# A selective scan whose last group splits its sum over n between TensorE and VectorE, and an out projection spread by token tile

**Profiler page.** One profiled execution on the slowest core, in us unless ns is written; L12 is line 12 of the kernel. 1 busy time (PEld: TensorE's weight loads), 2 busy tenths in 40 slices (PEclk: granted clock), 3 DMA queues, 4 the chain that ended last, 5 costly groups with the idle time before them and its releaser, 6 DMA issues. The chain is left out here.

```text
span 628.0 us, 6466 instructions; the slowest of 8 cores (622.3 to 628.0 us)
## 1 busy us (share of the span) xinstructions
PE 465.1 (74%) x1866; PEld 291.4 (46%) x1866; DVE 515.1 (82%) x1145; ACT 335.7 (53%) x546; POOL 407.2 (65%) x179
## 2 busy tenths in 40 slices
PE   2499799999899797996789987773777879350005
PEld 0376477775656454554465533333433435350003
DVE  4696754423899698999799999999999988499997
ACT  2322322225789899889789798875444421330002
POOL 0645533301999787897699997996999990097000
PEclk9999799998899798999799997995699999575557
DMA  7997613201532232236167367683243220000001
GB/s 213 323 325 212 200 46 97 68 1 52 184 85 84 84 80 71 79 118 191 21 230 241 95 203 238 203 250 117 73 148 112 97 68 0 1 1 1 1 1 67
DMA packets 25382, 73.47 MB, mean 117 GB/s; under 512 B 4019, under 2 KB 4659, under 8 KB 24260
## 3 DMA queue, kind: packets, MB, share of 16 engines
q1 hardware_dynamic: 25348, 73.07, 37.4%
HBM read 71.98 MB, written 1.08 MB: 116 GB/s over the span
## 5 line engine op out<-in xcount | busy, mean ns | idle before, releaser
L932 POOL TENSOR_TENSOR vy<-u_sb,bbc 128x1024 f32<-128x1024 f32 x128 | 302.1, 2397 | 69.6 <-DVE u_sb L1058 37.9
L1068 DVE TENSOR_TENSOR_SCAN hring<-bank_pair,vy 128x512 f32<-128x512 f32 x256 | 293.2, 1202 | 21.1 <-ACT bank_pair L774 9.6
L774 ACT ACTIVATE bank_pair<-dt_sb,alog 128x512 f32<-128x512 f32 x256 | 176.8, 691 | 67.4 <-DVE hring L1068 65.6
L497 PE MATMUL bank<-idn,hring 128*128 128x128 f32 x512 | 75.7, 295 | 55.6 <-DVE hring L1068 55.3
L497 PEld LDWEIGHTS bank<-idn,hring 128*128 128x128 f32 x512 | 61.5, 150 | 93.0 <-DVE hring L1068 87.0
L402 PE MATMUL bank<-hT_part,w_parts 128*128 128x512 f32 x384 | 98.7, 412 | 4.7 <-POOL hT_part L891 3.6
L511 PE MATMUL bank<-tmp,idn 128*128 128x512 f32 x192 | 95.4, 622 | 2.2 <-DVE zth L1087 2.2
L402 PEld LDWEIGHTS bank<-hT_part,w_parts 128*128 128x128 f32 x384 | 72.9, 192 | 27.8 <-issue 6.1
L884 POOL TENSOR_TENSOR w_parts<-wring,w_parts 128x1024 fp32r<-128x1024 f32 x16 | 38.5, 2415 | 55.3 <-DVE w_parts L1003 35.8
L750 ACT ACTIVATE tmp<-bank,ccm 128x512 f32<-128x512 f32 x96 | 65.0, 677 | 6.7 <-PE bank L497 6.7
L578 PE MATMUL bank<-wring,z_sb 128*128 128x512 f32 x128 | 58.9, 608 | 0.5 <-DVE z_sb L1107 0.5
(11 more groups left out here) (154 smaller groups left out, 542.0 us busy)
## 6 DMA issues: line engine op xcount, KB each, us to landing
wring<-in_w_in SPq DMA_DIRECT2D x32, 512.0 KB, 4.8
wring<-in_w_mod SPq DMA_DIRECT2D x32, 512.0 KB, 6.9
bbc<-b_rows SPq DMA_DIRECT2D x63, 256.0 KB, 4.2
dt_sb<-in_w_mod_cols SPq DMA_DIRECT2D x8, 1024.0 KB, 13.9
wring<-in_w_out SPq DMA_DIRECT2D x16, 512.0 KB, 3.5
vy<-in_x SPq DMA_DIRECT2D x4, 512.0 KB, 8.6
u_sb<-in_x SPq DMA_DIRECT2D x1, 1024.0 KB, 11.4
z_sb<-in_x_proj SPq DMA_DIRECT2D x1, 768.0 KB
```

The source lines that it names most:

```text
L497: mm = pe.transpose(ps[4 + tt][:, j * P:(j + 1) * P], hring[:, (GK * step + j) % HR, M0 + tt * P:M0 + (tt + 1) * P], idn[:])
L774: act.activation(ps[6 + i % 2][:], dt_sb[:, kt, :], ACT.Exp, scale=alog[:, kt, n:n + 1]).then_inc(s["da_ready"], 1)
L932: pool.tensor_tensor(vy[:, i % VR:i % VR + 2], u_sb[:, kt % UR:kt % UR + 2], b, ALU.mult).then_inc(s["v_ready"], 1)
L1068: dve.tensor_tensor_scan(hring[:, i % HR], ps[6 + i % 2][:], vslot(i), 0.0, ALU.mult, ALU.add).then_inc(s["scan_done"], 1)
```

**Starting point.**

| what | value |
|---|---|
| time, median of 3 runs | 630.33 us (628.35 to 632.29) |
| profiled execution: time | 629.96 us |
| profiled execution: span of the slowest core | 628.0 us |
| VectorE busy, share of the span | 515.1 us, 82% |
| TensorE busy | 465.1 us, 74% |
| GpSimd busy | 407.2 us, 65% |
| ScalarE busy | 335.7 us, 53% |
| 400 to 426 us: TensorE busy, granted clock | 18.64 us, 1.00 |
| 426 to 438 us: TensorE busy, granted clock | 4.70 us, 0.51 |
| 438 to 455 us: TensorE busy, granted clock | 12.10 us, 0.64 |
| 455 to 484 us: TensorE, VectorE, GpSimd busy, granted clock | 22.77, 29.00, 29.00 us, 1.00 |
| TensorE, one step's eight transposes (L497), at clock 1.00 | 1.09 us |
| TensorE, one step's sums over n (L511), at clock 1.00 | 1.88 us |
| TensorE, out projection of one kt, both token tiles (L578), at clock 1.00 | 3.60 us |

**Task.**

```python
def step(h, inp):                        # h: (batch, DIN=2048, N=16)
    x_t, dt_t, B_t, C_t = inp
    dA = jnp.exp(dt_t[..., None] * A)
    dBx = dt_t[..., None] * B_t[:, None, :] * x_t[..., None]
    h = dA * h + dBx
    y = jnp.einsum('bdn,bn->bd', h, C_t)
    return (h, y)
...
y = (ys + D_param[None, :, None] * xc) * jax.nn.silu(z)
return jnp.einsum('bdl,hd->blh', y, out_proj_w)
```

**Change tried.** The sums of the first seven steps of the last group (48 to 54) are made as in the other groups, by ScalarE and TensorE; then ScalarE copies the two part sums from PSUM to the SBUF tiles in which VectorE goes on from step 55. The out projection is issued by token tile and channel tile from a list: token tile 0 from step 50, token tile 1 from step 56 (its banks hold the part sums until then). The scratch of the floor of the gate rows moves from `tmp` to `xc_sb`, and its first piece waits for another semaphore.

```diff
-OUT_STEP = 4
+PE_SUMS = 55
+OUT_STEPS = ((50, 51, 53, 54, 55, 57, 58, 60, 60, 61, 62), (56, 56, 57, 57, 58, 59, 59, 60, 61, 61, 62))
...
 def out_units(step):
 
-    g, n = divmod(step, N)
-    return [n - OUT_STEP] if g == NG - 1 and OUT_STEP <= n < OUT_STEP + KD - GK else []
+    return [(kt, tt) for tt in range(MT) for kt, at in enumerate(OUT_STEPS[tt]) if at == step]
...
     if kind == "out":
-        return (NG - 1) * N + OUT_STEP + i
+        return OUT_STEPS[MT - 1][i] if i < len(OUT_STEPS[MT - 1]) else STEPS
...
-        signs = [tmp[:, 2 * i:2 * i + 2].rearrange("p a t -> p (a t)") for i in range(2)]
+        signs = [xc_sb[:, 2 * i:2 * i + 2].rearrange("p a t -> p (a t)") for i in range(2)]
...
-                    if 0 < step <= ON_DVE * N:
+                    if 0 < step <= PE_SUMS:
 
                         pe.wait_ge(s["hc_ready"], MT * (step - 1) + tt + 1)
                     elif step:
 
-                        pe.wait_ge(s["sum_done"], MT * (step - 1 - ON_DVE * N) + tt + 1)
+                        pe.wait_ge(s["sum_done"], MT * (step - 1 - PE_SUMS) + tt + 1)
...
-                    pe.matmul(ps[2 + tt][:], idn[:], weighed(step, tt), start=(n == 0), stop=(n == N - 1)).then_inc(s["acc_done"], 1)
+                    pe.matmul(ps[2 + tt][:], idn[:], weighed(step, tt), start=(n == 0), stop=(n == N - 1 or step == PE_SUMS - 1)).then_inc(s["acc_done"], 1)
...
+                if kt == 0 and MT - 1 in tiles:
+                    pe.wait_ge(s["part_copied"], MT)
...
+                if step == PE_SUMS:
+
+                    accumulate(step - 1)
                 turn_h(step)
                 if g and n == GATE_STEP:
                     turn_y(g - 1)
-                if 0 < step <= ON_DVE * N:
+                if 0 < step < PE_SUMS:
                     accumulate(step - 1)
...
-                if step < STEPS - 1:
-                    for kt in out_units(step):
-                        project_out(kt, range(MT))
+                for kt, tt in out_units(step):
+                    project_out(kt, [tt])
...
+            def copy_part_sums():
+
+                for tt in range(MT):
+                    act.wait_ge(s["acc_done"], MT * (PE_SUMS - 1) + tt + 1)
+                    act.activation(ysum(tt), ps[2 + tt][:], ACT.Copy).then_inc(s["part_copied"], 1)
...
                 decay(step, 2)
-                if 0 < step <= ON_DVE * N:
+                if step == PE_SUMS + 1:
+                    copy_part_sums()
+                if 0 < step <= PE_SUMS:
                     weigh_state(step - 1, 0)
                 decay(step, 3)
-                if 0 < step <= ON_DVE * N:
+                if 0 < step <= PE_SUMS:
                     weigh_state(step - 1, 1)
...
-                    pool.wait_ge(s["acc_done"], MT * ON_DVE * N)
+                    pool.wait_ge(s["gate_read"], GK * MT)
...
-                if n == 0:
-                    ins = ts(ysum(tt), ps[4 + tt][:], c, None, ALU.mult)
-                else:
-                    ins = dve.scalar_tensor_tensor(ysum(tt), ps[4 + tt][:], c, ysum(tt), ALU.mult, ALU.add)
-                ins.then_inc(s["sum_done"], 1)
+                if step == PE_SUMS:
+                    dve.wait_ge(s["part_copied"], tt + 1)
+                dve.scalar_tensor_tensor(ysum(tt), ps[4 + tt][:], c, ysum(tt), ALU.mult, ALU.add).then_inc(s["sum_done"], 1)
...
-                if step > ON_DVE * N:
+                if step > PE_SUMS:
                     add_state(step - 1, 0)
                 scan(GK * step + 2)
-                if step > ON_DVE * N:
+                if step > PE_SUMS:
                     add_state(step - 1, 1)
```

More of the change, by code:

```diff
@@ L202, in build @@
             pre_diag pre_turned pre_ev branch_mm y_scaled x1_done mix_diag mix_mm out_ready out_st ccb_done
-            act_own pool_own dve_own corner_done dt_read parts_ready sum_mm hc_ready acc_done y_copied w_high w_split hT_high hT_split""".split()
+            act_own pool_own dve_own corner_done dt_read parts_ready part_copied sum_mm hc_ready acc_done y_copied w_high w_split hT_high hT_split""".split()
         s = {n: ctx.enter_context(nc.semaphore(n)) for n in names}
@@ L524, in turn_last_y @@
                 for tt in range(MT):
-                    pe.wait_ge(s["sum_done"], MT * N * (NG - ON_DVE) - MT + tt + 1)
+                    pe.wait_ge(s["sum_done"], MT * (STEPS - PE_SUMS) - MT + tt + 1)
                     for j in range(GK):
```

**Forecast.** The prediction took GpSimd to bound the last group once VectorE lost its sums: 5.3 + 2.65 = 8.0 us, less 1.5 us for other waits, so 630.3 - 6.5 = 623.8 us, range 620.5 to 628.5 us.

**After the run.** Faster: a run takes 0.71% less time than it did.

The changed kernel took 626.16 us (median of 6 runs, 625.2 to 627.08) against 630.53 us (628.35 to 632.29) for the kernel before: a ratio of 0.9929, with a 95% interval of 0.9909 to 0.995, so 4.4 us less. On the chip of the first four experiments all kernels, the one before too (639.89 us), showed a lower granted clock on most cores and took longer ahead of the scan's last group. Some runs were slower still; these are left out of the ratios but not of the medians, so a ratio need not be the quotient of the medians beside it. The experiments are read by their ratios and by the stretch of the last group.

A forecast was written before the change was run, and what follows sets the result against it.

The forecast's parts named there:

- What VectorE loses: Last group, seven steps: 14 sums of 0.65 us leave VectorE, 9.1 us, all on the path that sets the end.
- What GpSimd gives back: Last group: GpSimd, 4.66 us of products a step plus floor pieces from step 54, becomes the pace; at most 8.0 us gained.
- the three times that it idled: GpSimd's waits for VectorE in the kernel before, counted as room to gain: 1.21 + 3.02 + 1.11 = 5.3 us.
- its slack at the group's end: GpSimd's last product, ready at 503.85 us, 2.65 us before the scan that reads it, counted as room to gain.
- other waits: Taken off the gain: 1.5 us for waits staying at the gate of group 2 and for the part sums' hand-over.
- the rival: TensorE can't hold the pace: three steps of 9.5 us at clock 0.51, 637 us; slower by over 1% given 0.07.
- The out projection only moves: Out projection on TensorE: its new order adds no work and has no term in the sum.

The follow-up runs named there:

- the first four experiments: Floor pieces late in the changed kernel, 0.9872, and kernel before, 0.9999; kernel before with out projection by token tile, 1.0013; changed kernel with token tile 0 from step 56, 1.0162.
- the second trace of the changed kernel: The change as it is, measured again against the kernel before on one chip: 628.54 us against 631.11 us, ratio 0.994.

**Why the prediction was right in direction and its gain half as high again as the measured one.**

**The main cause.** The kernel became faster because 14 sums of 0.65 us, 9.0 us, left VectorE, which had set the pace of the last group all but without a gap (0.15 us in the mean of the cores). It became faster by only 4.4 us (626.16 against 630.53 us) because GpSimd then held VectorE back at steps 54 and 56: the scans waited 4.1 us for its products, on every core, behind the first two of its five floor pieces. With two of the pieces moved to steps 60 and 62 and three behind step 63 the waits were gone and the stretch from the first scan of step 48 to the end of the last scan (the group) took 87.4 us instead of 91.5 us (94.2 us before the change). The time, 0.9872 of the kernel before (0.977 to 0.9975), is not shown to be shorter than with the change (0.9929), as what follows the scans grew by 1.5 us. The same move in the kernel before changed nothing in the group (94.4 us; ratio of the times 0.9999).

The measured time lies in the stated range of 620.5 to 628.5 us, but 1.7 of the 4.4 us are not from the mechanism: the group gained 2.7 us, what follows it 0.5 us, and the rest lies ahead of the changed steps and in which core was the slowest. With the group's gain alone the time would have been 627.8 us, still in the range.

**What VectorE loses: right.** The prediction took 9.1 us of VectorE time off the path. The profile shows 9.0 us less busy time.

**What GpSimd gives back: the step that was mis-sized.** The prediction said that GpSimd becomes the pace, and bounded what it leaves by the three times that it idled and by its slack at the group's end (how long its last product was ready before the scan that reads it), 5.3 + 2.65 = 8.0 us, less 1.5 us for other waits: a gain of 6.5 us. The group gained 2.7 us. GpSimd did become the pace, but by its floor pieces: with these late no scan waited for its products. Two things were wrong in the size of the term. First, a slack at the end can't pay for a shortage in the middle. GpSimd was short at steps 54 to 56, where VectorE had no sums left and two pieces stood. From step 56 on VectorE's sums made it the pace again, and the slack at the end stayed as it was: 2.7 us before and 2.6 us after, in the mean of the cores. Second, GpSimd's idle times gave 3.7 us (5.3 before, 1.6 after), and its first floor piece took 1.0 us of that, 4.63 instead of 3.64 us, since it now began 1.1 us before the end of VectorE's gate of group 2 (the one instruction that multiplies that group's result by silu(z)). That left 2.7 us by which GpSimd could be ready earlier, far from 8.0 us. Of the 1.5 us set aside for that gate and the hand-over of the part sums 0.7 us were used: the gate took 0.5 us more, and the copies held VectorE up by 0.23 us.

**TensorE: a small loss, foreseen as a rival, not as a term.** The prediction gave it nothing in the sum and 637 us as the worst case. VectorE's sums waited 0.9 us for it in the mean of the cores (0 to 1.6 us). The half clock that the rival assumed for steps 50 to 52 did not come; the granted clock was 1.00 from 426 to 444 us. It fell later, to 0.72 from 462 to 474 us, when TensorE had waited 4.75 us for the scans that GpSimd held back; with the five pieces late and no scan held back so, it was 1.00 there on seven of eight cores. Weights of the out projection that came late, 1.06 us on this core, added to the wait. Two traces of the changed kernel, 16 cores, show the two apart. On five cores the dip was short (0.87 in the mean from 47 to 60 us behind the first scan of step 48), and VectorE waited 0 to 0.4 us although the weights came 0.6 to 1.4 us late; on the other eleven it was long (0.74), and VectorE waited as long as the weights were late, 0.2 to 1.5 us, or up to 0.4 us longer.

**"The out projection only moves": right for the gain, too little said.** The new order alone, with the sums left on VectorE, took the same time as the kernel before (ratio 1.0013, 0.9968 to 1.0059), and its group was 1.5 us longer. But with the sums on TensorE and no out projection in steps 50 to 55 the kernel lost: VectorE then waited 5.7 us for TensorE, and the ratio was 1.0162 (1.0056 to 1.0267). The move is the room for the sums, not a move without effect; whether token tile 0 at its old steps 52 to 62 would have left room was not tried.

**The account of the group, in means of the cores:** 9.0 us removed, 4.1 us of new waits for GpSimd, 0.7 us more for TensorE (0.9 us after; 0.2 us before, at the gate of group 2), 0.3 us of new waits for ScalarE's decays, 0.2 us for the copies, 0.5 us for a longer gate (1.69 against 1.19 us) and 0.5 us by which the 64 scans themselves followed each other less closely (read on three cores) give a gain of 2.7 us, as measured. What follows the scans took 118.1 us instead of 118.6 us, and 118.4 us in the second trace of the changed kernel; the cause was not looked for.

The Trainium skill's page "Perfetto Trace Analysis" says in its section "Optimization Strategy" that a kernel can have several regimes in which the most-contended engine differs, and that the gaps are to be read within the regime of interest. This trace agrees: VectorE waited 4.1 us for GpSimd up to step 56 and not at all for it behind that step, and the forecast went wrong where its sum was made over both stretches at once.

**What to carry to other kernels.**

When work leaves the engine that sets the pace, ask of each step who comes next and how far ahead it is there: a slack read at the end of a stage can't be spent in its middle. Before taking work off one engine, move the odd jobs of the next-slowest engine out of the same steps; here these jobs ate 4.1 of 9.0 us, and had cost nothing at the same steps as long as VectorE set the pace. When the last resort is to put them behind the stage, look at what they meet there: here they made what follows 1.5 us longer.

**What the runs showed of the hardware that was not expected.**

VectorE and GpSimd held each other up, in most of the overlaps read here, when a VectorE instruction with two inputs in SBUF met a GpSimd instruction. With three floor pieces behind the last step, the timeline of core 7 shows it in VectorE's first norm:

```profile
512.95 2.77 POOL L925 TENSOR_SCALAR dt_sb<-dt_sb 128x1024 f32<-128x1024 f32 x1
513.29 1.24 DVE L1155 TENSOR_TENSOR hT<-dt_sb,u_sb 128x512 f32<-128x512 f32 x1
...
515.61 1.28 DVE L1160 SCALAR_TENSOR_TENSOR hT<-hT,mv,dt_sb 128x1024 f32<-128x1024 f32 x1
515.80 3.28 POOL L927 TENSOR_TENSOR dt_sb<-xc_sb,dt_sb 128x1024 f32<-128x1024 f32 x1
516.80 2.31 DVE L971 TENSOR_TENSOR sm<-sm 128x1 f32<-128x1 f32 x1
```

A product of one element per partition took 2.31 us (0.15 us in the changed kernel) and ended at 519.11 us, when GpSimd's instruction ended (519.08 us). That one took 3.28 instead of 2.36 us, the difference being about what was left of VectorE's instruction when it began. The add at 513.29 us took 1.24 instead of 0.69 us. Likewise, in the changed kernel, the gate of group 2 began 0.6 us before the end of a product of GpSimd and took 1.69 instead of 1.19 us, and the floor piece that GpSimd began 1.1 us before the gate's end took 1.0 us more; with the pieces moved, the product in its place did (3.34 instead of 2.36 us). The scans and the sums, which read one input from PSUM, showed nothing of the kind.

The Trainium skill's page "SBUF — State Buffer" says in "Who interferes with whom" that a VectorE instruction with two SBUF inputs contends with a GpSimd instruction that reads SBUF, and that the shared pair of ports is an exclusive lock. The 2.31 us and the 3.28 us agree. Not every overlap here does. The add was held up by 0.55 us, while GpSimd's instruction had 2.43 us left when it began. And in the kernel before the gate ran inside the first floor piece, and neither was longer (core 5):

```profile
443.81 3.64 POOL L905 TENSOR_SCALAR tmp<-dt_sb 128x1024 f32<-128x1024 f32 x1
...
444.74 1.19 DVE L1094 TENSOR_TENSOR z_sb<-zth,z_sb 128x1024 f32<-128x1024 f32 x1
```

Why, no run here shows.
